# Post-norm attention and gated feed-forward layer on 8 cores: another order of the steps in the front, in the first cycle and in the last one

**Profile.** The page is one execution under the profiler, slowest core; times in us unless marked ns, Lnnn a source line. Parts: engine busy times, 40 slices in busy tenths (PEclk is TensorE's granted clock), DMA queues, the critical chain, the costliest instruction groups (busy, mean ns, idle before and its releaser), DMA issues.

```text
span 1651.2 us, 23248 instructions; the slowest of 8 cores (1642.6 to 1651.2 us)
## 1 busy us (share of the span) xinstructions
PE 1596.1 (97%) x7394; PEld 722.0 (44%) x7394; DVE 913.5 (55%) x1166; ACT 698.9 (42%) x812; POOL 80.5 (5%) x148
## 2 busy tenths in 40 slices
PE   5899899999999999999999999999999999999998
PEld 2344344444444444444444444444444444444443
DVE  4998664456645674447645577455764556521212
ACT  3536661355513655216542265334561365512312
POOL 3011001100000100001000010000100000000000
PEclk9999999999999999999999999999999999999999
DMA  9999999988669566567566586564865654353931
GB/s 148 233 210 229 195 219 249 211 253 221 171 169 218 175 187 181 160 172 189 174 186 161 158 221 155 177 176 141 220 189 159 173 165 155 128 163 88 281 120 51
DMA packets 161448, 298.35 MB, mean 181 GB/s; under 512 B 67123, under 2 KB 67124, under 8 KB 161332
## 3 DMA queue, kind: packets, MB, share of 16 engines
q1 hardware_dynamic: 140596, 242.34, 49.8%
q0 software_dynamic: 20736, 54.54, 19.1%
HBM read 276.89 MB, written 46.14 MB: 196 GB/s over the span
## 4 chain that ended last, share of the span: by engine, by line
PE 85%; ACT 5%; SPq 3%; DMA 2%; issue 2%; DVE 2%; ACTq 0%; DVEq 0%
PE C_ps L886 17%; PE D_ps L886 17%; PE A_ps L868 11%; PE D_ps L1012 8%; PE C_ps L1012 8%; PE D_ps L989 6%; PE C_ps L989 5%; PE B_ps L868 5%; ACT junk L1130 1%; PE B_ps L949 1%; SPq L582 1%; DMA ring<-wo_s 1%; ACT L1167 1%; DMA wu_s<-wu_buf 1%; DVE runs L1196 1%
## 5 line engine op out<-in xcount | busy, mean ns | idle before, releaser
L886 PE MATMUL C_ps<-y1T,wg_buf 128*128 128x512 bf16 x1488 | 352.0, 379 | 5.8 <-ACT sgb L1167 5.8
L886 PE MATMUL D_ps<-y1T,wu_buf 128*128 128x512 bf16 x1488 | 352.7, 380 | 0.0
L1307 DVE TENSOR_TENSOR hbuf<-D_ps,sgb 128x512 bf16<-128x512 f32 x192 | 131.4, 684 | 192.6 <-PE D_ps L886 102.5
L1167 ACT ACTIVATE sgb<-C_ps,cv_sb 128x512 bf16<-128x512 f32 x192 | 129.9, 687 | 241.3 <-PE C_ps L886 239.0
L886 PEld LDWEIGHTS C_ps<-y1T,wg_buf 128*128 128x128 bf16 x1488 | 145.0, 98 | 183.4 <-issue 9.9
L886 PEld LDWEIGHTS D_ps<-y1T,wu_buf 128*128 128x128 bf16 x1488 | 145.9, 98 | 176.8 <-issue 3.2
L1130 ACT ACTIVATE junk<-work,stat 128x1024 bf16<-128x1024 f32 x60 | 68.8, 1147 | 342.8 <-DVE stat L1288 215.2
L1012 PE MATMUL D_ps<-ring,hbuf 128*128 128x512 bf16 x624 | 185.6, 379 | 0.0
L1012 PE MATMUL C_ps<-ring,hbuf 128*128 128x512 bf16 x624 | 185.6, 379 | 0.0
L868 PE MATMUL A_ps<-xT,wq_buf 128*128 128x512 bf16 x800 | 182.7, 382 | 2.0 <-DMA xT<-xy 2.0
L989 PE MATMUL C_ps<-ring,concat 128*128 128x512 bf16 x456 | 135.6, 379 | 4.1 <-DMA ring<-wo_s 4.1
(11 more groups left out here) (185 smaller groups left out, 1408.6 us busy)
## 6 DMA issues: line engine op xcount, KB each, us to landing
wg_buf<-wg_s SPq DMA_DIRECT2D x84, 512.0 KB, 4.6
wu_buf<-wu_s SPq DMA_DIRECT2D x84, 512.0 KB, 4.8
ring<-wd_s SPq DMA_DIRECT2D x150, 256.0 KB, 2.8
wq_buf<-wq_s SPq DMA_DIRECT2D x72, 512.0 KB, 4.0
ring<-wo_s SPq DMA_DIRECT2D x112, 256.0 KB, 3.1
out<-work POOLq DMA_DIRECT2D x28, 512.0 KB, 8.8
xy<-x POOLq DMA_DIRECT2D x32, 256.0 KB, 17.9
ring<-wd POOLq DMA_DIRECT2D x32, 256.0 KB, 13.5
```

The costliest lines, as they stand in the source:

```text
L886: m = t.matmul(ps[:, U % 2 * 512:U % 2 * 512 + 512], wbuf[:, woff + ki * 128:woff + (ki + 1) * 128], y1T[:, ki * ST:(ki + 1) * ST], start= ...
L1167: s.activation(sgb[U % 4][:], C_ps[:, U % 2 * 512:U % 2 * 512 + 512], AF.Silu, scale=cvap("inv127")).then_inc(a_sil, 1)
L1307: v.tensor_tensor(hbuf[:, a * ST:(a + 1) * ST], D_ps[:, U % 2 * 512:U % 2 * 512 + 512], sgb[U % 4][:], OP.mult).then_inc(v_h, 1)
```

**Timings so far.**

| | before |
|---|---|
| median of 3 runs | 1652.45 us (1650.28 to 1663.35) |
| profiled execution | 1652.76 us, span 1651.2 us |
| TensorE (PE) busy | 1596.1 us, 97% of the span |
| VectorE (DVE) busy | 913.5 us, 55% |
| ScalarE (ACT) busy | 698.9 us, 42% |
| mean of HBM traffic | 196 GB/s |

**Computes.**

```
# x: 16 sequences x 2048 rows x 1024; 16 heads of 64
x = layernorm(x + attn(x));  x = layernorm(x + ffn(x))

def attn(x):
    q, k, v = split(x @ w_qkv, 3)            # 1024 -> 3 x 1024
    q, k = elu(q) + 1, elu(k) + 1;  kv = k * v
    for decay in (sigmoid(alpha), sigmoid(beta)):     # one value per head
        run_kv[t] = decay * run_kv[t-1] + kv[t]
        run_k[t]  = decay * run_k[t-1]  + k[t]
        out += [q * run_kv / clip(sum_head(q * run_k), 1e-6)]
    return concat(out) @ w_out               # 2048 -> 1024
def ffn(x):                                  # int32 weights / 127, 3072 wide
    return (silu(x @ w_gate.T) * (x @ w_up.T)) @ w_down.T
```

**Patch.** The lists of the front and of the first cycle stand in another order on TensorE, ScalarE and VectorE, with the same steps. `q3` of the first cycle is now ahead of `v3`, so the transposing load of x waits for all three projections. The stores of gate/up blocks 9, 10 and 11 and the loads of blocks 12, 13 and 14, which the sync engine issued at the last units of the first cycle, are issued after `w1`, after the first and after the second half of `n0` in the next cycle. In the last cycle the second norm takes one Ln over all four row groups (`lnb`) after their squares, with two Exp behind it; before it was one Ln and one Exp for each pair.

```diff
-PE_PRO = ("k0 q0 v0 k1 den0.0 den0.1 q1 v1 tx0 tx1 tx2 tx3 k2 hk0 den1.0 den1.1 "
-          "q2 v2 hv0 hq0 k3 den2.0 den2.1 hk1 q3 v3 hv1 hq1 den3.0 den3.1 wp0.5")
+PE_PRO = ("k0 q0 v0 k1 den0.0 den0.1 tx0 tx1 tx2 tx3 q1 v1 k2 hk0 den1.0 "
+          "q2 den1.1 hv0 v2 k3 hq0 den2.0 hk1 den2.1 v3 q3 hv1 hq1 "
+          "den3.0 den3.1 wp0.5")
 PE_C0 = ("w0 hk2 wa1 den0.0 wb1 den0.1 wc1 hv2 hq2 ty0 ty1 ty2 ty3 k3 "
-         "g0 g1 den1.0 g2 den1.1 g3 g4 g5 g6 g7 g8 g9 g10 den2.0 g11 den2.1 "
-         "g12 v3 g13 g14 q3 g15 g16 g17 den3.0 g18 den3.1 g19 g20 g21 g22 g23")
+         "g0 den1.0 g1 g2 den1.1 g3 g4 g5 g6 g7 g8 g9 g10 q3 den2.0 g11 "
+         "den2.1 g12 v3 g13 g14 g15 g16 g17 g18 den3.0 g19 g20 den3.1 "
+         "g21 g22 g23")
-ACT_PRO = ("ek0 eq0 ek1 rc0.0 rc0.1 eq1 ex0 ex1 ex2 ex3 ek2 rc1.0 rc1.1 xk0 "
-           "eq2 xv0 xq0 ek3 rc2.0 rc2.1 xk1 eq3 xv1 xq1 rc3.0 rc3.1")
-ACT_C0 = ("ek0 eq0 xk2 ek1 rc0.0 rc0.1 eq1 sqa0 sqa1 ey0 ey1 xv2 ey2 ey3 xq2 "
-          "s0 s1 rc1.0 s2 rc1.1 s3 ek2 s4 s5 s6 s7 eq2 s8 s9 s10 rc2.0 ek3 "
-          "s11 rc2.1 s12 s13 s14 eq3 s15 s16 s17 rc3.0 s18 s19 rc3.1 "
-          "s20 s21 s22 s23")
+ACT_PRO = ("ek0 eq0 rc0.0 ek1 ex0 rc0.1 ex1 ex2 ex3 eq1 ek2 rc1.0 rc1.1 "
+           "xk0 xv0 eq2 xq0 rc2.0 rc2.1 ek3 eq3 xk1 xv1 xq1 rc3.0 rc3.1")
+ACT_C0 = ("ek0 eq0 xk2 ek1 rc0.0 rc0.1 eq1 sqa0 sqa1 xv2 ey0 ey1 ey2 ey3 "
+          "ek2 xq2 s0 s1 rc1.0 s2 s3 eq2 s4 s5 rc1.1 s6 s7 s8 s9 ek3 s10 "
+          "rc2.0 rc2.1 s11 s12 s13 s14 eq3 s15 s16 s17 s18 rc3.0 s19 s20 "
+          "s21 s22 rc3.1 s23")
-DVE_PRO = ("kphi0 sk0.0 sk0.1 qphi0 dr0.0 dr0.1 kv0 sv0.0 sv0.1 stc0 nu0.0 "
-           "nu0.1 of0.0 of0.1 kphi1 sk1.0 sk1.1 qphi1 dr1.0 dr1.1 kv1 sv1.0 "
...
+DVE_PRO = ("kphi0 sk0.0 sk0.1 qphi0 dr0.0 kv0 sv0.0 dr0.1 sv0.1 stc0 "
+           "kphi1 nu0.0 nu0.1 sk1.0 sk1.1 of0.0 kv1 of0.1 qphi1 dr1.0 "
...
-          "z1.2 z1.3 nma1 qphi1 y0 y1 sk1.0 sk1.1 dr1.0 dr1.1 kv1 sv1.0 h0 "
-          "sv1.1 h1 stc1 nu1.0 nu1.1 h2 of1.0 h3 of1.1 "
-          "h4 kphi2 sk2.0 h5 sk2.1 kv2 sv2.0 h6 sv2.1 h7 qphi2 h8 dr2.0 "
-          "dr2.1 h9 stc2 nu2.0 nu2.1 h10 of2.0 kphi3 h11 of2.1 sk3.0 h12 "
...
+          "z1.2 z1.3 nma1 sk1.0 qphi1 y0 y1 sk1.1 dr1.0 kv1 sv1.0 sv1.1 "
+          "h0 h1 dr1.1 stc1 nu1.0 kphi2 nu1.1 of1.0 h2 h3 sk2.0 h4 sk2.1 "
+          "kv2 of1.1 h5 h6 sv2.0 sv2.1 h7 qphi2 stc2 h8 h9 nu2.0 nu2.1 "
+          "h10 dr2.0 dr2.1 h11 of2.0 h12 kphi3 sk3.0 of2.1 sk3.1 h13 h14 "
...
-ACT_END = ("sqa0 sqa1 s0 s1 sqb0 s2 sqb1 s3 s4 s5 s6 s7 s8 s9 s10 s11 s12 s13 "
+ACT_END = ("sqa0 sqa1 s0 s1 qs0 s2 qs1 s3 lnb s4 s5 s6 s7 s8 s9 s10 s11 s12 s13 "
-           "r0.2 r0.3 r1.0 r1.1 nmb0 r1.2 r1.3 nmb1 h0 h1 h2 h3 o0 o1 h4 o2 o3 "
+           "r0.2 r0.3 r1.0 r1.1 nmb0 r1.2 r1.3 nmb1 h0 h1 h2 h3 h4 o0 o1 h5 o2 o3 "
...
         def x_transpose(sg):
             s.wait_ge(s_xbf[sg], 64)
-            s.wait_ge(p_q, live(4 * sg))
+            for read in (p_k, p_v, p_q):
+                s.wait_ge(read, live(4 * sg))
...
+        def late_gu(M):
+
+            store_gu("g", M)
+            store_gu("u", M)
+            load_gu(M + 3)
...
                     load_ring(ring_next(w_step(sg, a, j)))
+                if sg == 1 and a == 1:
+                    late_gu(9)
             elif kind == "n":
...
+                if sg == 0 and a == 0:
+                    late_gu(10 + b)
...
-                elif sg == 0 and (m < 5 or 8 <= m < 11):
-                    store_gu("g", m + (4 if m < 5 else 1))
-                    store_gu("u", m + (4 if m < 5 else 1))
+                elif sg == 0 and m < 5:
+                    store_gu("g", m + 4)
+                    store_gu("u", m + 4)
...
-                if M < NSG * NCK:
+                if M < NCK or NCK + 3 <= M < NSG * NCK:
                     load_gu(M)
...
+            elif kind == "qs":
+                s.wait_ge(v_nmb, 2 * sg + a + 1)
+                for c in (2 * a, 2 * a + 1):
+                    s.wait_ge(a_sq, n_sq)
+                    s.activation(
+                        junk[:], work[:, c * DM:(c + 1) * DM],
+                        AF.Square, bias=stat[:, 32 + c:33 + c],
+                        accum_out=stat[:, 36 + c:37 + c]
+                    ).then_inc(a_sq, 1)
+                    n_sq += 1
+            elif kind == "lnb":
+                s.wait_ge(a_sq, n_sq)
+                rs = stat[:, 40:44]
+                s.activation(rs, stat[:, 36:40], AF.Ln,
+                             bias=cvap("eps_ln"),
+                             scale=cvap("inv_dm")).then_inc(a_lnv, 1)
+                n_lnv += 1
+                s.wait_ge(a_lnv, n_lnv)
+                for half in range(2):
+                    rs = stat[:, 40 + 2 * half:42 + 2 * half]
+                    s.activation(rs, rs, AF.Exp,
+                                 scale=cvap("neghalf")).then_inc(a_rstb, 1)
```

More of the change, by code:

```diff
@@ L65 @@
           "s20 s21 s22 s23")
-DVE_PRO = ("kphi0 sk0.0 sk0.1 qphi0 dr0.0 dr0.1 kv0 sv0.0 sv0.1 stc0 nu0.0 "
[5 rows of a table removed]
-DVE_C0 = ("kphi0 sk0.0 sk0.1 z0.0 z0.1 z0.2 z0.3 qphi0 dr0.0 dr0.1 kv0 "
[7 rows of a table removed]
+DVE_PRO = ("kphi0 sk0.0 sk0.1 qphi0 dr0.0 kv0 sv0.0 dr0.1 sv0.1 stc0 "
[5 rows of a table added]
+DVE_C0 = ("kphi0 sk0.0 sk0.1 z0.0 z0.1 z0.2 z0.3 kv0 qphi0 dr0.0 dr0.1 "
[7 rows of a table added]
 DVE_CY = ("kphi0 sk0.0 sk0.1 z0.0 z0.1 z0.2 z0.3 kv0 sv0.0 sv0.1 z1.0 z1.1 "
@@ L102 @@
 W_PARTS = {"wa": range(0, 4), "wb": range(4, 6), "wc": range(6, NJ)}
-FROM_LAST = ("n", "r", "nmb", "sqb", "o")
+FROM_LAST = ("n", "r", "nmb", "sqb", "qs", "lnb", "o")
 def steps(pro, first, cyc, end):
@@ L120, in steps @@
             if 0 <= sg < NSG:
-                yield kind, sg, int(nums[0]), int(nums[-1])
+                yield kind, sg, int(nums[0] or 0), int(nums[-1] or 0)
 def w_step(sg, h2, j):
```

**Forecast.** TensorE, busy for 97% of the span, was taken to bound the kernel. Gains of 4 + 8 + 6 + 1 less 4 us returning made 15 us, so 1638 us was predicted, range 1627 to 1650 us.

**Effect.** New time over old: 1.0082, so slower.

The changed kernel takes 1667.08 us (median of 18 runs), the kernel before 1653.14 us. The ratio is 1.0082, with an interval of 1.0067 to 1.0097: 0.8% slower. The profiled execution took 1665.68 us.

A forecast was written before the change was run, and what follows sets the result against it.

The forecast's parts named there:

- the moved transfers free the queue and the DMA engines and give 6 us: Before x transposes and ring loads: later stores and loads remove waits of 2.0 and 4.1 us, giving 6 us.
- `q3` ahead of `v3` only helps: First cycle: counted only as one of the causes of the 8 us gain there, with no cost for earlier transposes.
- The front, 4 us: Pairs 1 and 2: a projection between denominator matmuls hides 7.6 us of Ln waits; busy VectorE limits the gain to 4 us.
- The first cycle, 8 us: Single waits of 3.09 us for h and 2.86 us for the denominator shrink; with the clock, 8 of some 15 us.
- the last one, 1 us: The end of the kernel, in the last cycle: the change gives 1 us.
- 4 us of waits that come back: Three stores and three loads land where the DMA share is 1.08, and moved waits return elsewhere: 4 us lost.
- The way to the other side: Late stores and loads hold back the down projection's ring loads in full DMA engines: 10 to 15 us, about 1656 us.
- The clock: Before 300 us: some us more to win where the clock stood at 0.83 or 0.96 after a wait.

**Why the prediction was wrong.**

I forecast 1638 us, a gain of 15 us, with a range up to 1650 us; the kernel takes 1667 us, 0.8% more than before. That is inside the band of 1% around no change that I gave 0.53, but on the side that I had not counted on. The main cause is where the change puts the transfers of the first cycle. With the engine orders of the change and the transfers where they were, the kernel takes 0.9958 of before, 7 us less. The four transposing loads of x at their new, earlier place make that 1.0114; the later stores and loads of gate/up blocks, with the transposes at the old place, make it 1.0051; both together, which is the change, give 1.0031, 1.0048 and, in the first measurement, 1.0082.

**That the moved transfers free the queue and the DMA engines and give 6 us, and that `q3` ahead of `v3` only helps: the step that failed.** It looked at what leaves the end of the first cycle and not at what comes in its place, and it put nothing down for the earlier transposes, which alone take the kernel with the new engine orders from 0.9958 to 1.0114, some 26 us. The list of TensorE is also the list of the sync engine, and `q3` ahead of `v3` in it moves the four transposes of x from 230 to 204 us, into the last casting loads of gate and up. On one core a gate block there took 32.2 us to land instead of 10.2 us, issuing the transposes took 48.5 us instead of 24.2 us, and TensorE waited 19.4 us for one block. The stores and loads that move out come back between 300 and 360 us in an in-order queue, where each load waits for the store ahead of it. With the transposes put back, the load for a v projection behind them was issued some 20 us later than before on the slowest core, 14 of them due to these stores and loads, and TensorE waited 18.6 us for it. In the kernel before, with nothing else changed, the later stores and loads cost 0.27%: the waits for the ring went, those for x stayed at up to 2.1 us, and the stretch of the first cycle got 3.1 us shorter, half of the 6 us; but behind it the cores lost up to 10.6 us.

**The front, 4 us**, from a projection between a denominator matmul and the next one's wait for the Ln. With the front alone new the ratio was 0.9993 (0.9983 to 1.0003), which is not clear of noise. The mechanism was right as far as it went: the waits for the Ln fell from 7.5 to 1.8 us on core 2 of the changed kernel, while those for VectorE there grew from 1.3 to 4.0 us. From the first projection to the first matmul of the output projection the cores took 82.9 to 83.7 us in the mean in four kernels with the old front, and 80.2 to 81.8 us in five kernels with the new one at full clock, so some 2.3 us of the 4 were there. With the front alone new the first cycle then took 2.0 us more than before (200.8 for 198.7 us from its first unit to that of the next cycle), in longer waits for x and for a gate block: a gain in the front was given back behind it. The profile of the kernel before had a hint of that, a DMA share of 1.02 or more in every 20 us from 20 to 180 us.

**The first cycle, 8 us** from earlier products h, gathered table loads and `q3` ahead of `v3`, **and the last one, 1 us, less 4 us of waits that come back.** With the front this makes 9 us net, and 7 us were measured with the transfers left in place. The sum is near, but its parts are not. The waits for x, a gate block and the ring were 12.9 us on one core (7.0, 3.2 and 2.7) where they had been 4.6 us (0.9 for x, 3.7 for the ring), so 8 us came back and not 4. Up to the first unit of the second cycle the cores gained only 3.6 us in the mean, which with the 8 us makes the 12 that I had counted for the front and the first cycle. The last cycle gave 2.8 us in the mean and not 1: from its first unit to its last matmul it takes 126.9 us on six cores and 128.5 us on two with the old norm, and 124.5 us on every core with the gathered one. TensorE's wait of 2.2 us for silu is gone there, and in the stretch below the clock stands at 1.00 instead of 0.96.

```profile
1520.00:1560.00 40.00, 37.78 (x169) 16.59 (x167) 9.71 (x14) 18.69 (x27) 2.46 (x4) 0.96 0.84 255
```

```profile
1520.00:1560.00 40.00, 40.00 (x187) 18.16 (x186) 11.02 (x24) 14.95 (x22) 2.13 (x4) 1.00 0.49 142
```

These are 1520 to 1560 us before and after, on the slowest core of each, in the columns engine busy time (TensorE, its weight loads, VectorE, ScalarE, GpSimd), granted clock, DMA share and GB/s. The kernel after is some 17 us behind the kernel before there, so the DMA columns don't hold the same transfers.

**The way to the other side** that I named, late stores and loads that hold up what stands behind them in full DMA engines, was the right kind, at 1656 us: with them alone the kernel before took 1657.47 us. What they held up was not the weights of the down projection but those of a v projection. I took the slower side as one mechanism, where two act; the larger one, the earlier transposes, I had not named.

**The clock.** I counted on some microseconds back from it. In the first measurement of the changed kernel, of 15 executions, 48 of 120 cores had a mean clock under 0.982, and in 14 executions one of them was the slowest core; the slowest of the others ended at 1649.5 us in the median, where the slowest of all ended at 1664.2 us. In all later runs, on three chips, no core was under 0.984, with this kernel or with any of its parts. So where the low clock comes, its cores are the last ones. It is not shown that it makes the step from 1.003 or 1.005 to 1.008: the changed kernel with the old front had a ratio of 1.0081 with no core under 0.987, and the one execution of the first measurement without a low core took 1664.86 us. What brings the low clock is open. Neither the front alone, nor all but the front, nor the whole change again brought it back, so these runs cannot say which part of the change it goes with, or whether with the chip.

**What to carry to other kernels.**

Where one list drives both the compute order and an in-order transfer queue, a swap of two compute steps is also a swap of transfers: write down for each transfer when it is issued and what is in flight then, before counting the compute waits it removes. Before counting the idle time of an engine as a gain, look at whether the DMA engines have room behind it: here their share was 0.86 to 1.10 from 20 us to the end of the first cycle, and 8 of some 12 us came back as waits for transfers, while the last cycle, with a DMA share of 0.46, kept its 2.8 us. A store and the load that waits for it, issued back to back in one queue, held up everything behind them for 2.3 and 6.8 us; other transfers between the two were not tried. And two moves of transfers that each look harmless are each to be priced on its own: with one a casting load and the ring load were late, with the other a projection's load, and on top of the new orders either took more than the 7 us that these gave.

**What the runs showed of the hardware.**

**Transposing loads among casting loads.** Four transposes of 256 KB each took 12.80 us to issue and 4.7 us each to land behind the casting loads, and 48.47 us and 29.1 us beside them (29.3 to 47.8 us to issue on the eight cores when the earlier transposes were measured without the later stores and loads), while casting loads of 512 KB went from 13.8 to 32.2 us. From 225 to 250 us core 2 of the changed kernel moved 76 GB/s in the mean, and some 40 GB/s behind 233 us with its DMA engines all busy; with the transposes late it moved 222 GB/s in the same stretch. The Trainium skill, "DMA: Bandwidth & Descriptors", in "Latency and other measured facts", gives a DMA transpose 261 GB/s on one kernel, with a middle dimension that is not contiguous. Here, taking 1 MB over the time to issue the four, it is 82 GB/s behind the casting loads and 22 GB/s beside them. The two differ, and for this kernel the measurement decides; but ring loads were still landing beside the faster four, so no run here shows what a transpose does alone.

**A third level of the clock.** On pairs of neighbouring cores TensorE's granted clock fell to 0.81 of full speed, between the levels of 2.4 GHz and 1.2 GHz, and stayed there for about 161 us (47 to 208 us on cores 0, 1, 6 and 7, 151 to 311 us on cores 4 and 5; on core 5 with a stretch at 0.50 from 247 to 256 us, around a break in TensorE's work of 7.9 us). Two microseconds of core 0, one at the start of the low stretch and one behind its end:

```profile
48.00:49.00 1.00, 1.00 (x6) 0.44 (x4) 0.00 (x0) 0.00 (x0) 0.00 (x0) 0.81 0.97 242
...
209.00:210.00 1.00, 1.00 (x6) 0.43 (x5) 1.00 (x2) 0.98 (x2) 0.00 (x0) 1.00 1.22 242
```

It came back to 1.00 while TensorE was busy all the time, and from 420 us to the last cycle all eight cores ran dense matmuls at 1.00. The Trainium skill, "TensorE: Matmul & The Clock Gate", in "Part 1: The HAM clock gate", describes a third state of 13/16 from a peak-current limiter that takes a whole die and holds while the load lasts. The size agrees (0.81); that it covers the die and lasts with the load doesn't: cores 2 and 3 of the same die stayed at 1.00 beside cores 0 and 1, and it ended under load.
